# Turning queries and keys once per tile and spreading them by transfers, in a small vision transformer on one core

**Profiler page.** How to read it: one execution, slowest core, us unless ns; L and a number is a source line. 1 busy time by engine, 2 the same in 40 slices (tenths; PEclk the granted TensorE clock), 3 DMA queues, 4 the chain that set the end, 5 groups by cost and what they waited for, 6 DMA issues and landing times.

```text
span 328.4 us, 6322 instructions
## 1 busy us (share of the span) xinstructions
PE 310.3 (94%) x1924; PEld 263.4 (80%) x1924; DVE 204.2 (62%) x549; ACT 165.5 (50%) x383; POOL 164.1 (50%) x170
## 2 busy tenths in 40 slices
PE   4999999989999999979999899999999999999995
PEld 4987556669888888868788788999998999989773
DVE  0256548889988888998988269678512232222476
ACT  0201544796766677475443674424253456554273
POOL 2001555735988778568002257777683345532351
PEclk9999999999999999999997999999999999999999
DMA  7581611112411111129523366564642366671563
GB/s 244 177 311 55 240 36 58 55 56 86 151 49 47 46 47 46 48 74 411 226 98 96 96 179 197 151 172 124 178 137 104 89 200 205 186 221 63 177 200 94
DMA packets 19959, 44.57 MB, mean 136 GB/s; under 512 B 2292, under 2 KB 12210, under 8 KB 19676
## 3 DMA queue, kind: packets, MB, share of 16 engines
q1 hardware_dynamic: 16380, 36.36, 34.0%
q0 software_dynamic: 2400, 6.56, 6.5%
q10 hardware_dynamic: 1152, 1.32, 1.3%
HBM read 37.01 MB, written 7.22 MB: 135 GB/s over the span
## 4 chain that ended last, share of the span: by engine, by line
PE 58%; SPq 16%; DMA 10%; DVE 9%; POOL 3%; issue 3%; ACT 1%; DVEq 1%; POOLq 0%; ACTq 0%
SPq L353 13%; PE banks L1674 12%; PE banks L1683 11%; PE banks L1588 11%; PE banks L1367 8%; PE banks L1412 5%; DMA vrep_sb<-v_rows 3%; PE banks L1417 3%; DVE h_sb L1355 2%; PE banks L1581 2%; DMA v_rows<-v_sb 2%; SPq L360 2%; DMA qk_sb<-y_rows 2%; PE banks L1661 2%; PE banks L1623 1%
## 5 line engine op out<-in xcount | busy, mean ns | idle before, releaser
L1674 PE MATMUL banks<-qn_sb,w_sb 128*128 128x128 f32 x400 | 49.0, 276 | 0.8 <-issue 0.8
L1674 PEld LDWEIGHTS banks<-qn_sb,w_sb 128*128 128x128 f32 x400 | 46.7, 192 | 1.3 <-issue 1.2
L1683 PE MATMUL banks<-w_sb,sq_sb 128*128 x200 | 47.1, 379 | 0.0
L531 POOL DMA_INDIRECT y_rows<-pT_sb,sidx_sb x25 | 24.8, 992 | 42.6 <-DVE pT_sb L1288 42.0
L525 POOL DMA_INDIRECT qn_sb<-z_rows,gidx_sb x25 | 26.7, 1068 | 37.4 <-DVE gidx_sb L1190 20.6
L723 ACT ACTIVATE qn_sb<-banks,col_sb 128x128 f32<-128x128 f32 x50 | 20.1, 454 | 42.2 <-PE banks L1661 42.2
L1288 DVE TENSOR_TENSOR pT_sb<-banks,p_sb 128x256 f32<-128x256 f32 x25 | 10.6, 425 | 48.3 <-PE banks L1683 42.3
L1683 PEld LDWEIGHTS banks<-w_sb,sq_sb 128*128 128x128 f32 x200 | 36.7, 190 | 4.3
L734 ACT ACTIVATE sq_sb<-banks,col_sb 128x128 f32<-128x128 f32 x100 | 31.3, 364 | 15.2 <-PE banks L1674 12.3
L1367 PE MATMUL banks<-patch_sb,wtok_sb 128*128 128x252 f32 (+1 forms) x120 | 26.1, 380 | 4.3 <-DMA wtok_sb<-in_w_tok 4.3
L1367 PEld LDWEIGHTS banks<-patch_sb,wtok_sb 128*128 128x128 f32 x120 | 22.7, 206 | 6.6 <-DMA wtok_sb<-in_w_tok 4.3
(11 more groups left out here) (251 smaller groups left out, 640.3 us busy)
## 6 DMA issues: line engine op xcount, KB each, us to landing
w_sb<-in_w SPq DMA_DIRECT2D x25, 512.0 KB
w_sb<-in_w SPq DMA_DIRECT2D x1, 4096.0 KB, 12.5
vrep_sb<-v_rows SPq DMA_DIRECT2D x33, 114.0 KB
patch_sb<-in_patches SPq DMA_DIRECT2D x3, 756.0 KB, 4.5
qk_sb<-y_rows SPq DMA_DIRECT2D x10, 224.0 KB, 5.7
v_rows<-v_sb SPq DMA_DIRECT2D x11, 114.0 KB
z_rows<-h_sb SPq DMA_DIRECT2D x11, 114.0 KB
out_rows<-h_sb SPq DMA_DIRECT2D x10, 112.0 KB
```

The costliest lines, as they stand in the source:

```text
L531: pool.indirect_dma_start(out=y_dram, out_offset=bass.IndirectOffsetOnAxis(ap=sidx_sb[:, j:j + 1], axis=0), in_=ys_sb[:, s * D:(s + 1) * D ...
L1674: last = nc.tensor.matmul(bank[2 + 2 * s + c // 2][:, (c % 2) * 128:(c % 2 + 1) * 128], w1_sb[:, w0:w0 + 128], xsT_sb[:, (2 * s + k) * 128 ...
L1683: last = nc.tensor.matmul(bank[6 + s][:, 0:D], hidT_sb[:, s * HID + k * 128:s * HID + (k + 1) * 128], w2_sb[:, ds(e * 4 * D + k * D, D)], ...
```

**Starting point.**

| what | value |
|---|---|
| measured time, median of three executions | 331.59 us |
| span of the profiled execution, first to last instruction | 328.4 us |
| PE busy, whole span | 310.3 us (94%) |
| DVE, ACT, POOL busy, whole span | 204.2, 165.5, 164.1 us |
| granted TensorE clock, mean | 0.995 |
| chain that ended last: PE, SPq, DMA, DVE | 58%, 16%, 10%, 9% |
| 102 to 112 us: PE, DVE, ACT, POOL busy | 9.54, 8.88, 7.24, 8.59 us of 10 |
| 102 to 112 us: mean busy share of the 16 DMA engines, GB/s | 0.14, 46 |
| 142 to 152 us: PE busy | 8.36 us of 10 |
| SPq: issue of a 128 KB load of 128 rows, early in the span | 0.44 us |

**Reference program.**

```python
h = tokens(x)                      # 32 images x 38 rows x 256, float32
def attn(x, Wq, Wk, Wv, gq, bq, gk, bk, Wo, bo):     # H = 16 heads of 16
    q = (x @ Wq.T).reshape(N, L, H, 16).transpose(0, 2, 1, 3)   # k, v alike
    q = layernorm(q, gq, bq)       # over the 16 of a head
    k = layernorm(k, gk, bk)
    s = jnp.where(causal, einsum('nhld,nhmd->nhlm', q, k), -1e30)
    out = einsum('nhlm,nhmd->nhld', softmax(s), v)
    return out.transpose(0, 2, 1, 3).reshape(N, L, 256) @ Wo.T + bo
h = h + attn(layernorm(h), ...)
h = h + ffn(layernorm(h), ...)     # mixture of 8 experts, 2 chosen; gate; 3 rotations
```

**Modification.** Queries and keys of a tile are normalised once by GpSimd (512 columns in all), turned by four transposes into one PSUM bank, and copied by three ScalarE operations into a staging tile of 128 partitions. SyncE stores that tile to DRAM; three loads of SyncE (keys) and three of ScalarE's queue (queries) bring each image's part to its 32 partitions. The loads write runs of 76 floats (keys) and 38 floats (queries), 8 for each of 32 partitions. The preparation is four tiles ahead, and the final operands have three slots. The VectorE work on keys is gone. Each load of the values is cut into one of 36 rows and one of 2. The loop over tiles is unrolled on all engines. The attention output's turn moves to another bank.

```diff
+        def load_qk(eng, t, keys):
+            eng.wait_ge(d_stage[t % 2], 16 * (t // 2 + 1))
+            if t >= QRING:
+                eng.wait_ge(scored, 2 * (t - QRING + 1))
+            s = t % QRING
+            rows = qk_dram[s].rearrange("(n r) c -> r n c", r=32)
+            for i in range(IPT):
+                r = slice(32 * i, 32 * i + 32)
+                if keys:
+                    eng.dma_start(kc_sb[r, s * CH:(s + 1) * CH].rearrange("p (n c) -> p n c", c=2 * SEQ),
+                                  rows[:, :, T + 2 * SEQ * i:T + 2 * SEQ * (i + 1)]).then_inc(d_qk[s], 16)
+                else:
+                    qd = qd_sb[r, s * NH // 2 * T:(s + 1) * NH // 2 * T].rearrange("p (n m) -> p n m", m=T)
+                    eng.dma_start(qd[:, :, SEQ * i:SEQ * (i + 1)], rows[:, :, SEQ * i:SEQ * (i + 1)]).then_inc(d_qk[s], 16)
...
                 for g in range(IPT):
-                    sp.dma_start(vrep_sb[g * SEQ:(g + 1) * SEQ, at:at + IPT * D].rearrange("p (i d) -> p i d", d=D),
-                                 v_dram[t * T:(t + 1) * T, :].rearrange("(i j) d -> j i d", j=SEQ)).then_inc(d_vrep[t % RING], 16)
+                    for a, b in ((0, 36), (36, SEQ)):
+                        sp.dma_start(vrep_sb[g * SEQ + a:g * SEQ + b, at:at + IPT * D].rearrange("p (i d) -> p i d", d=D),
+                                     rows[a:b]).then_inc(d_vrep[t % RING], 16)
+
+            def store_qk(t):
+                sp.wait_ge(stage_set, t + 1)
+                if t >= QRING:
+                    sp.wait_ge(d_qk[t % QRING], 96 * (t // QRING))
+                sp.dma_start(qk_dram[t % QRING].rearrange("(h p) c -> p h c", h=2), stage(t)).then_inc(d_stage[t % 2], 16)
...
-            for t in range(RING, NT):
-                load_v(t)
+            for t in range(NT - 3):
+                if t + RING < NT:
+                    load_v(t + RING)
+                load_qk(sp, t + 3, 1)
+                if t + 4 < NT:
+                    store_qk(t + 4)
...
+            def keep_qk(t):
+                act.wait_ge(qk_turned, t + 1)
+                if t >= 2:
+                    act.wait_ge(d_stage[t % 2], 16 * (t // 2))
+                nc.scalar.activation(stage(t)[:, :, 0:T], bank[2][:, 0:2 * T].rearrange("p (h m) -> p h m", h=2), ACT.Identity,
+                                     scale=col(C_GQ), bias=col(C_BQ))
+                src = bank[2][:, 2 * T:4 * T].rearrange("p (h i m) -> p h i m", h=2, i=IPT)
+                dst = stage(t)[:, :, T:QKW].rearrange("p h (i a m) -> p h i a m", i=IPT, a=2)
+                for a in range(2):
+                    last = nc.scalar.activation(dst[:, :, :, a, :], src, ACT.Identity, scale=col(C_GK + a), bias=col(C_BK + a))
+                last.then_inc(stage_set, 1)
...
             def attn_step(t, s):
...
+                keep_pT(t)
                 if ahead(t, 1):
                     exp_half(t + 1, 1 - s, 0)
                     exp_half(t + 1, 1 - s, 1)
+                if ahead(t, 3):
+                    load_qk(act, t + 3, 0)
                 if behind(t, 1) and ahead(t, 1):
                     keep_attT(t - 1)
+                if ahead(t, 4):
+                    keep_qk(t + 4)
...
             for t in range(EARLY, NT):
                 qkv_step(t, t % 2)
+                if 7 <= t < 10:
+                    keep_qk(t - 7)
+                if 8 <= t < 10:
+                    load_qk(act, t - 8, 0)
...
+            def turn_qk(t):
+                pe.wait_ge(qkn_set, t + 1)
                 if behind(t, 1):
+                    pe.wait_ge(stage_set, t)
+                for n in range(4):
+                    at = t % 2 * 2 * D + n * 128
+                    last = nc.tensor.transpose(bank[2][:, n * T:(n + 1) * T], qn_sb[0:T, at:at + 128], identT)
+                last.then_inc(qk_turned, 1)
...
             def attn_step(t, s):
...
+                if ahead(t, 1):
+                    scores(t + 1)
+                if t == 0:
+                    busy(1)
+                turn_probs(t, s)
                 if behind(t, 2):
+                    output(t - 2)
                 values(t, s)
                 if behind(t, 1) and ahead(t, 1):
+                    turn_att(t - 1, 1 - s)
+                if ahead(t, 4):
+                    turn_qk(t + 4)
```

More of the change, by code:

```diff
@@ L28 @@
 CH = NH * SEQ
-RW = NH * IPT
 RING = 4
+QRING = 3
+QKW = 3 * T
 E, HID = 8, 512
@@ L72, in sem @@
             return ctx.enter_context(nc.semaphore(name))
+        qk_dram = nc.dram_tensor("qk_rows", (QRING, 2 * 128, QKW), fp32, kind="Internal").ap()
         z_dram = nc.dram_tensor("z_rows", (NT * T, D), fp32, kind="Internal").ap()
@@ L86, in early_sb @@
                 return early.enter_context(nc.sbuf_tensor(name, [128, width], dt))
-            qd_sb = early_sb("qd_sb", 2 * NH // 2 * T, fp32)
-            kc_sb = early_sb("kc_sb", 2 * CH, fp32)
+            qd_sb = early_sb("qd_sb", QRING * NH // 2 * T, fp32)
+            kc_sb = early_sb("kc_sb", QRING * CH, fp32)
             vrep_sb = early_sb("vrep_sb", RING * IPT * D, fp32)
@@ L107, in vit_kernel @@
         qn_sb = sb("qn_sb", 2 * IPT * D)
-        kn_sb = sb("kn_sb", 2 * IPT * D)
+        kn_sb = sb("kn_sb", 2 * 512)
         p_sb = sb("p_sb", E * D + G * 512)
@@ L150, in vit_kernel @@
         a_sb, aT_sb = patch_sb[:, 0:G * 512], wqkv_sb
+        stage_sb = patch_sb[:, G * 512:G * 512 + 4 * QKW]
         tmp_sb = p_sb[:, 2 * CH:2 * CH + 2 * IPT * D]
@@ L208, in vit_kernel @@
             sem("qk_made"), sem("v_made"), sem("qk_squared_cr"), sem("v_kept_cr"), sem("ss_set_cr"))
-        rs_set, qn_set, kn_set, q_turned, k_turned = sem("rs_set"), sem("qn_set"), sem("kn_set"), sem("q_turned"), sem("k_turned")
-        q_kept, ka_kept, kv_kept, v_spread = sem("q_kept"), sem("ka_kept"), sem("kv_kept"), sem("v_spread")
+        rs_set, qkn_set, qk_turned = sem("rs_set"), sem("qkn_set"), sem("qk_turned")
+        stage_set, v_spread = sem("stage_set"), sem("v_spread")
+        d_stage = [sem("d_stage0"), sem("d_stage1")]
+        d_qk = [sem(f"d_qk{n}") for n in range(QRING)]
         scored, shifted_cr, max_set, probs_set = sem("scored"), sem("shifted_cr"), sem("max_set"), sem("probs_set")
@@ L278, in parts @@
             return [(2, T)] + ([(0, 2)] if lead else [])
[L280 to L287, removed]
-                step(t, t % 2)
[L290 to L302, removed]
+        def attn_tiles(step):
+            for t in range(NT):
+                step(t, t % 2)
@@ L304, in ahead, with stage, att_bank @@
+        def stage(t):
+            return stage_sb[:, t % 2 * 2 * QKW:(t % 2 + 1) * 2 * QKW].rearrange("p (h c) -> p h c", h=2)
+        def att_bank(t):
+            return bank[2][:, 0:2 * T] if t >= NT - 2 else bank[1][:, 256:256 + 2 * T]
         def ahead(t, n):
-            return not isinstance(t, int) or t + n < NT
+            return t + n < NT
         def behind(t, n):
-            return not isinstance(t, int) or t >= n
+            return t >= n
         EARLY = 4
@@ L351, in load_v @@
                 at = t % RING * IPT * D
+                rows = v_dram[t * T:(t + 1) * T, :].rearrange("(i j) d -> j i d", j=SEQ)
                 for g in range(IPT):
-                    sp.dma_start(vrep_sb[g * SEQ:(g + 1) * SEQ, at:at + IPT * D].rearrange("p (i d) -> p i d", d=D),
-                                 v_dram[t * T:(t + 1) * T, :].rearrange("(i j) d -> j i d", j=SEQ)).then_inc(d_vrep[t % RING], 16)
+                    for a, b in ((0, 36), (36, SEQ)):
[6 more added lines that the diff above has]
+                sp.dma_start(qk_dram[t % QRING].rearrange("(h p) c -> p h c", h=2), stage(t)).then_inc(d_stage[t % 2], 16)
             for t in range(NT):
@@ L362, in _ @@
                     load_v(t - 1)
-            sp.dma_start(aT_sb[:, :], gens_t).then_inc(d_gen, 16)
-            for t in range(RING, NT):
-                load_v(t)
+                if t == 7:
+                    store_qk(0)
+                if t == 8:
+                    store_qk(1)
+                if t == 9:
+                    load_qk(sp, 0, 1)
+                    store_qk(2)
+            load_qk(sp, 1, 1)
+            store_qk(3)
+            load_qk(sp, 2, 1)
+            sp.dma_start(aT_sb[:, :], gens_t).then_inc(d_gen, 16)
+            for t in range(NT - 3):
[4 more added lines that the diff above has]
+                    store_qk(t + 4)
             sp.wait_ge(pv_made, NT)
@@ L446, in norm @@
                 if t >= 2:
[L447 to L455, removed]
+                    pool.wait_ge(qk_turned, t - 1)
+                pool.tensor_tensor(qn_sb[0:T, t % 2 * 2 * D:(t % 2 + 1) * 2 * D].rearrange("p (g d) -> p g d", d=HD),
+                                   qk_sb[0:T, t * 2 * D:(t + 1) * 2 * D].rearrange("p (g d) -> p g d", d=HD),
+                                   rs_sb[0:T, t * 2 * NH:(t + 1) * 2 * NH].unsqueeze(2).broadcast_to([T, 2 * NH, HD]),
+                                   ALU.mult).then_inc(qkn_set, 1)
             def spread(t):
```

(173 more changed lines are left out.)

**Effect.** Change in run time: +2.6%.

The changed kernel takes 339.12 us (median of four executions, 337.82 to 341.61) beside 331.63 us before: ratio 1.0257, 95% interval 1.0212 to 1.0302. It is slower, and outside the range of 313 to 338 us. Measured a second time it took 335.42 us beside 330.5 us, ratio 1.0144 (1.0089 to 1.0200). The size varies, the direction does not. Executions in which the chip's slower state was seen are left out of the ratios.

The account below looks back on a forecast made before the run. The prediction took TensorE to set the attention loop's pace, with VectorE close behind. From 331.6 us it took off 13 us and added back 5 us, giving 324 us, range 313 to 338 us.

Parts of the forecast that it names:

- free 1.26 us a step: Attention loop, TensorE: turning queries and keys falls from 16 transposes, 1.68 us, to four, about 0.42 us, saving 1.26 us.
- the value loads, each cut in two, issue faster: Value loads in the loop: 36 rows should spread over more than about two DMA engines; they issued in 2.4 us each.
- the forecast had 5.9: Attention loop: the new step was put at 5.9 us, where it was 7.31 us before.
- took 13 us off: Best case: about 8 loop steps at 1.4 us give 11 us, and GpSimd's late value-load wait, 1.6 to 1.2 us, goes.
- the transfers' 7 us a step hides: Loop transfers: small runs take 4.5 us a step, 7 us with values and stores; loading several tiles ahead hides most.
- ScalarE pays in the loop only for issuing its loads: Loop, ScalarE: three query loads issued amid its critical copies, estimated at 0.4 to 0.9 us each.
- took back 5 us: Loss of 5 us: transfers not hidden, ScalarE's query-load issues, and its waits for stores inside the projection steps.
- The way to slower that was named: Loop: dearer small runs or a stalled ScalarE queue give 341 us; slower by over 0.5% had chance 0.28.
- dearer than 47 ns: Small query and key runs cost more than 47 ns each, the price estimated from a value load's 1 KB runs.
- ScalarE's queue full at 2.4 us a load: Loop: three query loads take 7.2 us a step on ScalarE beside its copies; the step becomes about 8.5 us.

**Why the prediction was wrong.**

**What held.** The forecast said that TensorE sets the pace of the loop before, that 16 transposes a tile fall to four and free 1.26 us a step, and that the value loads, each cut in two, issue faster. The transposes fell from 1.68 us to 0.39 us. Six value loads issue in 2.22 us a tile where three took 7.2. With both changes of order described below, a step is 5.9 us on average, from 7.25 before; the forecast had 5.9. What it did not say is that SyncE was as close to the pace as TensorE: three value loads at 2.40 us are 7.2 us of issuing a step, so the step could hardly have fallen without the cut.

**The step that failed.** The forecast took 13 us off, nearly all of it in the loop; measured, the loop is 3.2 us shorter. The forecast said that several tiles are loaded ahead, so that most of the transfers' 7 us a step hides, and that ScalarE pays in the loop only for issuing its loads. The depth of four tiles is there in the buffers, but not in ScalarE's order. ScalarE must wait in line for the store of tile t+3 to land before it may issue that tile's query loads, and only behind them does it make the staging tile of t+4 (the copy of its queries and keys that goes to DRAM), with which the next store starts. So there is one store under way at a time, and the step is a sum: 4.02 us for the store, 1.36 us to issue three loads, 1.67 us for the copies, with gaps 7.19 us. The step averages 7.18 us, against 7.25 before, although TensorE's work in it fell. ScalarE stands for 25.2 us in six steps. With the query loads issued behind the copies, the same transfers and one changed place in the order, the step is 5.6 to 6.3 us and the kernel takes 332.1 us, 1.0048 of the one before, in place of 1.0144 to 1.0257.

**The start was undersized.** The forecast took back 5 us for the start and the issues together. The start alone is 7.3 us: ScalarE waits for the first store inside the projection steps, TensorE stops for 4.9 us, and runs at a granted clock of 0.80 from 62 to 72 us. With only the first query loads moved behind the projections, TensorE's wait is 0.76 us and the first scores start at 70.25 us and not at 74.99; four executions take 327.8 to 334.1 us.

**The main cause.** The kernel is slower, and not 2.3% faster, because ScalarE waits in its program order for stores to land, in the loop and ahead of it. With the query loads moved at both places and every transfer kept, it takes 322.1 us, 0.9757 of the one before, 3.8 to 4.9% less than the changed kernel by the ratios. The gain that the forecast saw is there, and the order of issue had consumed it: the loop is then 11.4 us shorter than before, and the start still 3.8 us longer. Which of the two places costs more is not settled: the kernel takes 332.1 us with the move in the loop alone and 327.8 to 334.1 us with the move ahead of it alone, beside 329.9 us before. Nor is the limit gone with both: SyncE issues its key loads, which wait for a store, ahead of the next store, so that stores still follow each other every 6.0 us.

**The way to slower that was named.** It had small runs (contiguous pieces of 152 and 304 bytes) dearer than 47 ns, or ScalarE's queue full at 2.4 us a load and a step of 8.5 us. The queue was not full: a query load issues in 0.47 us. The small runs do not set the step: with only one in eight of them loaded, in the order of the changed kernel, it stays at 7.15 us. ScalarE did stall, but on a semaphore ahead of the load and not in it. The Trainium skill ("DMA: Bandwidth & Descriptors", on the anatomy of one DMA) has the rule to read this by, that any semaphore wait happens on the issuing sequencer before dispatch; the trace agrees, with 4.15 us of idle ScalarE ahead of 1.36 us of issuing. The volume still costs something: with one run in eight the kernel takes 328.7 us, 7 to 10 us less than the changed kernel and a little over half of what both moves bring, at a mean clock of 0.99 and not 0.96. What one small run costs was not measured.

**What stays open.** Of the first profile's 8.6 us, 4.6 lie behind the loop. The granted clock is 0.89 there from 195 to 210 and from 315 to 330 us, and also from 135 to 150 us, at the loop's end. In a second profile of the same kernel that stretch is 184.5 us, as before the change, and the clock falls at the loop's front instead (0.60 from 90 to 105 us). The mean clock is 0.945 to 0.975 in eight executions of the changed kernel and 0.995 to 1.0 in the executions of the kernel before, so the change lowers it; that the gaps in TensorE's work do this is argued from where they lie. The kernel before has one such fall too, 0.89 from 165 to 180 us, with TensorE busy throughout. Where the clock falls, and how much of the time this is, was not settled. That the two were measured at different times, perhaps on different chips, may be a part of 339.1 against 335.4 us.

**What to carry to other kernels.**

A prefetch is only as deep as the in-order wait that guards it: write down, for each engine that issues a load, what it waits for and what it does next, and close the loop from one store to the next. If an engine that also computes issues a load that depends on a store, put the load behind the work that feeds the next store, and keep such waits out of the stages ahead. A queue with nothing else to do is no cure by itself: here SyncE's key loads stand ahead of its next store and close the loop again, at 6.0 us a step. Count a store in such a cycle at its landing time (3.8 to 4.5 us in this loop for 342 KB), not at its share of bandwidth.

**What was not expected of the hardware.**

In two profiles of one kernel the granted clock fell at different places: to 0.89 in three stretches behind 135 us in one, to 0.60 from 90 to 105 us in the other, with idle time of TensorE ahead of it (1.17 us ahead of 136.1, 1.85 us ahead of 196.6 and 1.56 us ahead of 319.1 us in the first, 1.94 us ahead of 85.1 us in the second). And with about 10 us more of matmuls without use ahead of the loop the median rose by only 2.65 us, with overlapping intervals; the clock was 1.00 from 75 to 105 us in that kernel's profile.
